# Transposing tokens as two f16 halves instead of one f32 tile

### What is the reference?

```python
xn = layernorm(x)                       # x: (8, 2048, 1024) f32, eps 1e-5
q, k, v = xn @ Wq.T, xn @ Wk.T, xn @ Wv.T      # 16 heads of 64
w = sigmoid(q @ k.T / 8);  w = w / (w.sum(-1) + 1e-6)
attn = (w @ v) @ Wo.T
gf = global_net(xn.mean(axis=1))        # gelu, gelu, sigmoid: one number per sequence
out = xn
for _ in range(3):
    tf = coupling_net(out)              # 1024-1024-512-256-1, gelu, sigmoid
    out = out + (0.1 + range_ * (0.7*gf + 0.3*tf - 0.5) * 2) * twist(out)
return x + attn + out
```

### Which lines change?

ScalarE normalises each tile twice, once into an f16 buffer (xth, the high half) and once into the f32 buffer as before. VectorE subtracts the two into an f16 low half (xtl), in the token layout. TensorE transposes eight f16 blocks of the high half and eight of the low half with an f16 identity, into the same PSUM tile read as f16, and the two copies out of PSUM (ScalarE high, VectorE low) are plain copies. The f32 identity is loaded and cast once. The rounds of scales cover tile 0, tile 1, tiles 2 and 3, and then four tiles each, in place of four rounds of four tiles. The order of the loads, of VectorE's and ScalarE's work at the start, and of transposes and values on TensorE (one tile ahead in place of two) moves with it.

```diff
--- before.py
+++ after.py
@@ -32,6 +32,8 @@
 
 QK_AHEAD = 16
 QK_FILL = [[2, 1, 3], [2, 1, 3], [0, 0, 0]]
+
+LN_GROUPS = [(0, 1), (1, 2), (2, 4), (4, 8), (8, 12), (12, 16)]
 
 KV = [1, 5, 10]
 
@@ -73,7 +75,7 @@
         C16 = C.bitcast(F16)
         wblk = [sbt("wblk0", [128, 1024]), sbt("wblk1", [128, 1024])]
         co = sbt("co", [128, 6 * FT])
-        ident = sbt("identb", [128, 128])
+        ident = sbt("identb", [128, 128], F16)
         bias = sbt("biasb", [128, 20])
         sc3 = sbt("sc3b", [128, 3])
         w4gc = sbt("w4gcb", [128, 4])
@@ -113,6 +115,9 @@
         lnv = sem("lnv")
         std_done = sem("std_done")
         xnt_done = sem("xnt_done")
...
         axn_done = sem("axn_done")
         xtp_done = sem("xtp_done")
         xhi_done = sem("xhi_done")
@@ -196,6 +201,9 @@
         w3_st = B[:, 4096:5120]
         gw2_sb = co[:, 0:1024]
         xnt = [B[:, 8192 + r * 1024: 9216 + r * 1024] for r in range(2)]
+        xth = [B16[:, 26624 + r * 2048: 27648 + r * 2048] for r in range(2)]
+        xtl = [B16[:, 27648 + r * 2048: 28672 + r * 2048] for r in range(2)]
+        id_st = B[:, 15360:15488]
         axn = B[:, 10240:11264]
         tmp = axn
         vst = [B[:, 11264 + r * 512: 11776 + r * 512] for r in range(4)]
@@ -245,12 +253,16 @@
         thg, coef_a, coef_b, coef_t = (small[:, 150 + i: 151 + i] for i in range(4))
         b4h, gb3h, inv_s, one = (small[:, 154 + i: 155 + i] for i in range(4))
         s_x, s_t, s_tn, b_p, b_m = (small[:, 160 + 16 * i: 176 + 16 * i] for i in range(5))
+        ps16 = [p.bitcast(F16) for p in ps]
         mvv = mv.rearrange("p (t k) -> p t k", t=4)
         abv = ab.rearrange("p (t k) -> p t k", t=NTT)
 
         def sums_upto(i):
 
             return (i // NKT) * 15 + max(i % NKT, 1)
+
+        def ln_group(t):
+            return [t < hi for _, hi in LN_GROUPS].index(True)
 
         def x_tile(t):
             return bass.AP(x_h, t * 128 * 1024, [[1024, 128], [1, 1024]])
@@ -297,13 +309,14 @@
 
         @block.sync
         def _(sp):
-            for t in range(4):
-                sp.dma_start(x_sb[t], x_tile(t)).then_inc(x_in[t], 16)
-                if t == 0:
-                    sp.dma_start(ident[:, :], ident_s.ap()).then_inc(ident_in, 16)
             for i in range(2):
+                sp.dma_start(x_sb[i], x_tile(i)).then_inc(x_in[i], 16)
+                if i == 0:
+                    sp.dma_start(id_st, ident_s.ap()).then_inc(ident_in, 16)
                 sp.dma_start(wv_st[0][:, i * 2048:(i + 1) * 2048].rearrange("p (k o) -> p k o", k=4),
                              v_cols(i)).then_inc(wv_in[i], 16)
+            for t in range(2, 4):
+                sp.dma_start(x_sb[t], x_tile(t)).then_inc(x_in[t], 16)
             for t in range(4, 8):
                 sp.dma_start(x_sb[t], x_tile(t)).then_inc(x_in[t], 16)
             sp.dma_start(bias[:, :], bias_s.ap()).then_inc(const_in, 16)
@@ -419,12 +432,17 @@
         def _(pe):
             def transposes(t):
 
-                pe.wait_ge(xnt_done, t + 1)
                 if t >= 2:
+                    pe.wait_ge(xhi_done, t - 1)
                     pe.wait_ge(xlo_done, t - 1)
+                pe.wait_ge(xth_done, t + 1)
                 for c in range(NCH):
-                    tp = pe.transpose(ps[t % 2][:, c * 128:(c + 1) * 128],
-                                      xnt[t % 2][:, c * 128:(c + 1) * 128], ident[:, :])
+                    pe.transpose(ps16[t % 2][:, c * 128:(c + 1) * 128],
+                                 xth[t % 2][:, c * 128:(c + 1) * 128], ident[:, :])
+                pe.wait_ge(xtl_done, t + 1)
+                for c in range(NCH):
+                    tp = pe.transpose(ps16[t % 2][:, 1024 + c * 128: 1152 + c * 128],
+                                      xtl[t % 2][:, c * 128:(c + 1) * 128], ident[:, :])
                 tp.then_inc(xtp_done, 1)
 
             def values(h, t):
@@ -434,6 +452,7 @@
                 if i >= 4:
                     pe.wait_ge(va_done, i - 3)
                 if h == 0:
+                    pe.wait_ge(xhi_done, t + 1)
                     pe.wait_ge(xlo_done, t + 1)
                 ts_ = slice(t * 128, (t + 1) * 128)
                 for kc in range(NCH):
@@ -505,13 +524,14 @@
                     mm.then_inc(a_done, 1)
 
 
-            pe.wait_ge(ident_in, 16)
+            pe.wait_ge(id_done, 1)
             transposes(0)
+            values(0, 0)
             transposes(1)
-            for t in range(NTT):
+            for t in range(1, NTT):
+                if t + 1 < NTT:
+                    transposes(t + 1)
                 values(0, t)
-                if t + 2 < NTT:
-                    transposes(t + 2)
             for t in range(NTT):
                 values(1, t)
 
@@ -715,41 +735,47 @@
 
             def stats(t):
 
-                g, r = t // 4, t % 4
+                g, r = ln_group(t), t % 4
                 dve.wait_ge(x_in[t % 8], 16 * (t // 8 + 1))
                 for h in range(2):
                     dve.bn_stats(bnst[:, r * 12 + h * 6: r * 12 + h * 6 + 6],
                                  x_sb[t % 8][:, h * 512:(h + 1) * 512]).then_inc(bn_done, 1)
                 dve.wait_ge(bn_done, 2 * (t + 1))
-                if g > 0 and r == 0:
+                if t == LN_GROUPS[g][0] and g > 0:
                     dve.wait_ge(lnv, 7 * g)
                 dve.bn_aggr(mv[:, 2 * r:2 * r + 2], bnst[:, r * 12:(r + 1) * 12]).then_inc(ag_done, 1)
 
             def scales(g):
 
-                gs = slice(4 * g, 4 * g + 4)
-                dve.wait_ge(ag_done, 4 * (g + 1))
-                dve.tensor_scalar(ve, mvv[:, :, 1], LN_EPS, None, ALU.add).then_inc(lnv, 1)
+                lo, hi = LN_GROUPS[g]
+                gs, m = slice(lo, hi), slice(lo % 4, lo % 4 + hi - lo)
+                dve.wait_ge(ag_done, hi)
+                dve.tensor_scalar(ve[:, m], mvv[:, m, 1], LN_EPS, None, ALU.add).then_inc(lnv, 1)
                 dve.wait_ge(std_done, g + 1)
-                dve.reciprocal(r0, std).then_inc(lnv, 1)
+                dve.reciprocal(r0[:, m], std[:, m]).then_inc(lnv, 1)
                 dve.wait_ge(lnv, 7 * g + 2)
-                dve.tensor_tensor(lt, r0, r0, ALU.mult).then_inc(lnv, 1)
+                dve.tensor_tensor(lt[:, m], r0[:, m], r0[:, m], ALU.mult).then_inc(lnv, 1)
                 dve.wait_ge(lnv, 7 * g + 3)
-                dve.tensor_tensor(lt, lt, ve, ALU.mult).then_inc(lnv, 1)
+                dve.tensor_tensor(lt[:, m], lt[:, m], ve[:, m], ALU.mult).then_inc(lnv, 1)
                 dve.wait_ge(lnv, 7 * g + 4)
-                dve.tensor_scalar(lt, lt, -0.5, 1.5, ALU.mult, ALU.add).then_inc(lnv, 1)
+                dve.tensor_scalar(lt[:, m], lt[:, m], -0.5, 1.5, ALU.mult, ALU.add).then_inc(lnv, 1)
                 dve.wait_ge(lnv, 7 * g + 5)
-                dve.tensor_tensor(rstd[:, gs], r0, lt, ALU.mult).then_inc(lnv, 1)
+                dve.tensor_tensor(rstd[:, gs], r0[:, m], lt[:, m], ALU.mult).then_inc(lnv, 1)
                 dve.wait_ge(lnv, 7 * g + 6)
-                dve.scalar_tensor_tensor(nmr[:, gs], mvv[:, :, 0], -1.0, rstd[:, gs],
+                dve.scalar_tensor_tensor(nmr[:, gs], mvv[:, m, 0], -1.0, rstd[:, gs],
                                          ALU.mult, ALU.mult).then_inc(lnv, 1)
 
+            def low_tokens(t):
+
+                dve.wait_ge(xnt_done, t + 1)
+                dve.tensor_tensor(xtl[t % 2], xnt[t % 2], xth[t % 2], ALU.subtract).then_inc(xtl_done, 1)
+
             def low_half(t):
 
                 ts_ = slice(t * 128, (t + 1) * 128)
-                dve.wait_ge(xhi_done, t + 1)
-                dve.tensor_tensor(xlv[:, :, ts_], ps[t % 2].ap().rearrange("p (c t) -> p c t", c=NCH),
-                                  xhv[:, :, ts_], ALU.subtract).then_inc(xlo_done, 1)
+                dve.wait_ge(xtp_done, t + 1)
+                dve.tensor_copy(xlv[:, :, ts_], ps16[t % 2][:, 1024:2048].rearrange(
+                    "p (c t) -> p c t", c=NCH)).then_inc(xlo_done, 1)
 
             def value_weights(i):
 
@@ -758,21 +784,32 @@
                 dve.tensor_tensor(wv_lo[h][:, ks], wv_st[h][:, ks], wv_hi[h][:, ks],
                                   ALU.subtract).then_inc(wvl_done, 1)
 
-            for t in range(4):
-                stats(t)
+            dve.wait_ge(ident_in, 16)
+            dve.tensor_copy(ident[:, :], id_st).then_inc(id_done, 1)
+            stats(0)
             scales(0)
             value_weights(0)
+            low_tokens(0)
             low_half(0)
+            stats(1)
+            scales(1)
             value_weights(1)
-            for t in range(4, NTT):
-                stats(t)
-                if t % 4 == 3:
-                    scales(t // 4)
-                if t > 4:
-                    low_half(t - 4)
-            for t in range(NTT - 4, NTT):
+            low_tokens(1)
+            stats(2)
+            stats(3)
+            scales(2)
+            for t in range(1, NTT):
+                if t + 1 < NTT:
```

(33 more changed lines are left out.)

### Where does the old version spend its time?

One profiled execution on the slowest core, in us unless ns is written; L12 is line 12 of the kernel. 1 busy time (PEld: TensorE's weight loads), 2 busy tenths in 40 slices (PEclk: granted clock), 3 DMA queues, 4 the chain that ended last, 5 costly groups with the idle time before them and its releaser, 6 DMA issues.

```text
span 2214.4 us, 38369 instructions; the slowest of 8 cores (2184.3 to 2214.4 us)
## 1 busy us (share of the span) xinstructions
PE 2167.2 (98%) x13940; PEld 1141.3 (52%) x13940; DVE 1305.6 (59%) x1537; ACT 958.8 (43%) x1508; POOL 36.9 (2%) x19
## 2 busy tenths in 40 slices
PE   6999999999999999999999999999999999999999
PEld 3444557687777777777874333333333333333444
DVE  5420452635354444444436999988888888888322
ACT  3421112434343443434435665565666566665111
POOL 2300000000000000000000000000000000000000
PEclk9889999999999999999999999999999999999999
DMA  8141330101010101000041020201010102000332
GB/s 244 66 148 53 98 84 6 38 17 35 6 44 6 35 8 42 16 25 15 16 134 29 20 77 20 58 1 58 1 58 1 58 1 77 1 1 1 95 95 95
DMA packets 72694, 104.25 MB, mean 47 GB/s; under 512 B 3776, under 2 KB 54080, under 8 KB 70464
## 3 DMA queue, kind: packets, MB, share of 16 engines
q1 hardware_dynamic: 72512, 101.80, 15.3%
HBM read 68.24 MB, written 33.55 MB: 46 GB/s over the span
## 4 chain that ended last, share of the span: by engine, by line
PE 86%; DVE 9%; issue 3%; ACT 1%; DMA 0%; DVEq 0%; SPq 0%; ACTq 0%
PE accp L645 16%; DVE slotA L1083 5%; PE sc L468 5%; PE sc L470 5%; PE sc L469 5%; PE sc L630 4%; PE sc L502 4%; PE sc L503 4%; PE sc L504 4%; PE sc L634 4%; PE sc L632 4%; PE sc L702 3%; PE sc L704 2%; PE sc L706 2%; PE sc L572 2%
## 5 line engine op out<-in xcount | busy, mean ns | idle before, releaser
L1299 ACT ACTIVATE slotC<-sc 128x1024 f32<-128x1024 f32 x342 | 336.1, 1024 | 215.3 <-PE sc L635 188.7
L1083 DVE TENSOR_TENSOR slotA<-slotA,slotC 128x1024 f32<-128x1024 f32 x300 | 367.3, 1224 | 32.5 <-ACT slotC L1299 3.4
L645 PE MATMUL accp<-slotC 128*64 128x512 f32 x684 | 327.9, 602 | 0.0
L647 PE MATMUL accp<-slotC 128*64 128x512 f32 x684 | 327.9, 602 | 0.0
L914 DVE TENSOR_TENSOR slotB<-slotB 128x512 f16<-128x512 f32 x168 | 115.7, 689 | 237.0 <-ACT slotB L1231 236.5
L1299 ACT ACTIVATE wblk<-sc 128x1024 f32<-128x1024 f32 x170 | 168.5, 1025 | 107.3 <-PE sc L635 93.6
L630 PE MATMUL sc<-slotC 64*128 64x512 f16 x512 | 195.1, 381 | 1.9 <-ACT co L1283 1.0
L631 PE MATMUL sc<-slotC 64*128 64x512 f16 x512 | 195.2, 381 | 0.0
L468 PE MATMUL sc<-slotA,slotB 128*128 128x512 f16 x512 | 194.9, 381 | 0.0
L469 PE MATMUL sc<-slotA,slotB 128*128 128x512 f16 x512 | 194.8, 380 | 0.0
L470 PE MATMUL sc<-slotA,slotB 128*128 128x512 f16 x512 | 194.8, 380 | 0.0
(11 more groups left out here) (213 smaller groups left out, 4530.0 us busy)
## 6 DMA issues: line engine op xcount, KB each, us to landing
qk_d<-slotB SPq DMA_DIRECT2D x64, 256.0 KB, 3.2
slotC<-qk_d SPq DMA_DIRECT2D x16, 1024.0 KB, 8.3
slotB<-x SPq DMA_DIRECT2D x16, 512.0 KB, 7.9
v_d<-slotB SPq DMA_DIRECT2D x32, 256.0 KB, 2.4
slotC<-v_d SPq DMA_DIRECT2D x8, 1024.0 KB, 13.5
slotA<-x SPq DMA_DIRECT2D x16, 512.0 KB, 5.1
out<-slotA SPq DMA_DIRECT2D x16, 512.0 KB, 3.7
slotB<-w SPq DMA_DIRECT2D x9, 512.0 KB, 7.1
```

Source lines behind the costliest of these rows:

```text
L645: pe.matmul(acc_b[0:64, :], v[:, kt * 128: kt * 128 + 64], w[:, 0:512], start=(kt == 0), stop=(kt == NKT - 1))
L647: pe.matmul(acc_b[64:128, :], v[:, kt * 128 + 64: kt * 128 + 128], w[:, 512:1024], start=(kt == 0), stop=(kt == NKT - 1)).then_inc(av_done, 1)
L1083: dve.tensor_tensor(acc, acc, sig[i % 6], ALU.add).then_inc(asum_done, 1)
L1299: act.activation(sig[i % 6], ps[i % 3][:, :], AF.Sigmoid, scale=0.125).then_inc(sig_done, 1)
```

### How long did it take before?

| what | value |
|---|---|
| time, median of 3 | 2288.48 us (2195.09 to 2484.51) |
| the profiled execution's own time | 2216.01 us |
| its span, slowest core (core 3) | 2214.4 us |
| spans of the 8 cores | 2184.3 to 2214.4 us |
| mean granted TensorE clock, core 0 / core 3 | 0.996 / 0.982 |
| TensorE busy, share of the span | 2167.2 us, 98% |
| VectorE busy | 1305.6 us, 59% |
| ScalarE busy | 958.8 us, 43% |
| GpSimd busy | 36.9 us, 2% |
| chain that ended last | TensorE 86%, VectorE 9%, waiting for issue 3% |

### Faster or slower?

Run time went up by 1.1%.

| | before | after |
|---|---|---|
| median of 17 timings | 2195.53 us | 2231.24 us |
| lowest timing | 2192.42 us | 2205.47 us |
| ratio after / before | | 1.0107, 95% interval 1.007 to 1.0144 |
| profiled execution | 2216.01 us | 2224.68 us |
| mean granted clock, slowest core | 0.982 | 0.980 |

The kernel became 1% slower. The ratio leaves out timings in which one die's clock was down for long; what is left still holds shorter stretches at 0.81, and the two profiles show them on different cores (2 and 3 before, 0 and 1 after).

What follows compares the result with a forecast made beforehand. TensorE was taken to bound the first 150 us once started; unchanged TensorE work and a start costing about 7 us (0.3%), set beside 2216 us profiled and 2195.09 us lowest before, gave 2212 us, range 2190 to 2300.

Steps and rivals of the forecast that it cites:

- Should stay hidden: First 150 us: the extra ScalarE pass and VectorE subtraction per tile fit in those engines' free half, adding no time.
- The start: First tiles: first value matmul at 20.6 us against 23.25, tile 1's values near 38 against 30.55; about 7 us lost.
- The earlier start: Tile 0: its statistics alone suffice, scales some 4 us sooner, first value matmul at 20.6 us; gain lost again by tile 1.
- Sixteen f16 blocks for eight f32 blocks: TensorE's transposes: twice as many blocks at half the time each come out even with 1.22 us per f32 group.
- The rival: TensorE's transposes: weight loads hold the sixteen blocks, costing 23 us; 2260 us with longer 0.81; slower by over 2%: chance 0.05.
- The predicted sum: Whole kernel: earlier first values and later tile 1 values together lose about 7 us, 0.3%.

### Why was the prediction wrong?

**Main cause.** The change lengthens each tile's way to its transposes by a second ScalarE pass of 1.23 us and a VectorE subtraction of 1.22 us, in an order where TensorE has only one tile in hand. TensorE waits for them, and each core at full clock loses 13 us of the first stage, against the 7 us that the prediction had. Shown by leaving the two steps out: with the same order, sixteen blocks and plain copies, the stage's first value half ended at 120.8 us, against 132.9 us with them and 119.8 us before, and the kernel's ratio to before was 1.0017 (interval 0.9991 to 1.0042, on another chip) in place of 1.0107. That run left the low half of the tokens out of its result.

**"Should stay hidden" was the step that failed.** The prediction counted busy time: half of VectorE's and ScalarE's time was free, so the extra pass and subtraction would not show. They had the time, but not in time. A round of scales for four tiles comes just ahead of its first tile, and the tile's way then runs through everything. The round for tiles 4 to 7 after the change, one core, timeline:

```profile
46.78 0.16 DVE L765 SCALAR_TENSOR_TENSOR small<-small 128x4 f32<-128x4 f32 x1
47.15 1.24 ACT L1154 ACTIVATE slotB<-slotB,small 128x1024 f16<-128x1024 f32 x1 [1.82 <-DVE small L765]
48.29 1.23 ACT L1156 ACTIVATE slotB<-slotB,small 128x1024 f32<-128x1024 f32 x1
48.79 0.61 PE L440 MATMUL sc<-identb,slotB 128*128 128x128 f16 x8
...
49.62 1.23 DVE L771 TENSOR_TENSOR slotB<-slotB 128x1024 f16<-128x1024 f32 x1 [2.68 <-ACT slotB L1156]
...
50.99 0.61 PE L444 MATMUL sc<-identb,slotB 128*128 128x128 f16 x8 [1.60 <-DVE slotB L771]
```

The scales were ready at 46.9 us, the low half at 50.9; TensorE had finished the high half's transposes and stood 1.60 us, with the next value block behind it in its order. This came at each of the three later rounds and cost 2 us each: 6 us that the prediction didn't have. Before, the values had two tiles' transposes ahead of them and one pass of 1.24 us on the way, and from the first value matmul on TensorE's waits came to 0.8 us, 0.55 of them right ahead of that matmul.

**The start was right in path, and in size partly by luck.** The prediction added up VectorE's work in order and put tile 1's values near 38 us against 30.55, a loss of 7 us. They began at 36.14 us against 30.48, 5.7 us late. The end of tile 1's block was 7.05 us late only because 1.4 us came on top, from matmuls at half clock (granted 0.50) behind the idle stretch, 428 ns apart in place of 216; the prediction had no such term. The first value matmul came at 19.13 us (20.6 predicted). The earlier start was lost again, as it said. With the two steps left out, tile 1's copy started at 36.57 us, 0.65 behind before, so the loss at the start hangs on them too. The half clock was no cost of its own: with TensorE kept busy there by matmuls nobody reads, tile 1's block ended 1.6 us sooner, counted from the first value matmul, TensorE waited that much longer at the next round, and the stage ended at 133.6 us.

**Sixteen f16 blocks for eight f32 blocks were even**, as predicted. In the steady state at full clock eight f32 blocks took 0.87 us from their first to the next value matmul, sixteen f16 blocks 0.89 us (core 4, before and after):

```profile
35.66 1.04 PE L426 MATMUL sc<-identb,slotB 128*128 128x128 f32 x8
36.53 0.38 PE L443 MATMUL accp<-slotC,slotA 128*128 128x512 f16 x1
```

```profile
56.77 0.61 PE L440 MATMUL sc<-identb,slotB 128*128 128x128 f16 x8
...
57.66 0.38 PE L462 MATMUL sc<-slotC,slotA 128*128 128x512 f16 x1
```

The rival, that weight loads hold the blocks (23 us), did not happen.

**Order and longer way together.** The f16 halves with the old order lost 5.1 us of the stage, the new order with f32 transposes 4.4 us, the new order with sixteen blocks but without the two steps 0.9 us, and the whole change 13.0. So the two steps cost 5 us in the old order and 12 in the new. That the order took away the lead which would have covered them is a reading of this, not a separate measurement.

**The size of the median.** The predicted sum was 7 us; the waits are 13 us a core, and at like clock the kernels differ by 12.2 us (first timings) and 10.9 us (timed again on another chip), 0.5 to 0.6%. The rest of the measured 1.07% is stretches of some 160 us at 0.81 on a pair of cores: 7 of the 11 timings in the ratio had one after, 1 of 13 before. In the second timing 6 of 7 of the kernel before had them too, so the change isn't needed for them; whether it made them more frequent in the first is open. Two cores of one execution after the change, one with a stretch and one without (windows; PEclk is third from the end):

```profile
70.00:90.00 20.00, 20.00 (x114) 10.14 (x113) 7.38 (x17) 11.57 (x13) 7.95 (x4) 0.81 0.30 93
```

```profile
70.00:90.00 20.00, 18.42 (x121) 9.73 (x120) 9.25 (x20) 11.80 (x14) 10.02 (x3) 1.00 0.35 93
```

In 20 us the first did 114 TensorE instructions without a gap, the second 121 with gaps of 1.6 us.

### What carries over to other kernels?

Free busy time on a helper engine hides added work only where the bounding engine has enough of its own work in hand; count the latency from the last shared input (here the scales) to the first instruction that needs the result, and compare it with the work that the bounding engine has left to do meanwhile. When a change both lengthens that way and takes a tile of lead away, price the two together. And move a step that two engines share on both of them: VectorE's half of a round, moved alone, made the stage end 7 us later.

### What did the runs show of the hardware?

GpSimd's running sum slowed down without any change to it: 2387 ns before, 3272 ns after (f32, 128x1024; before, then after, core 4).

```profile
L416 POOL TENSOR_TENSOR slotB<-slotB 128x1024 f32<-128x1024 f32 x14 | 33.4, 2387 | 49.4 <-ACT slotB L1116 49.4
```

```profile
L429 POOL TENSOR_TENSOR slotB<-slotB 128x1024 f32<-128x1024 f32 x14 | 45.8, 3272 | 47.8 <-ACT slotB L1156 47.8
```

Each sum starts 0.1 us after VectorE's subtraction of the same tile, as both wait for the same pass, and is longer by about what is left of it (3.34 us in place of 2.35). Once the order was the other way, and the subtraction took 2.37 us in place of 1.23, ending 1.1 us behind the sum:

```profile
37.72 2.35 POOL L429 TENSOR_TENSOR slotB<-slotB 128x1024 f32<-128x1024 f32 x1 [0.31 <-ACT slotB L1156]
...
38.77 2.37 DVE L771 TENSOR_TENSOR slotB<-slotB 128x1024 f16<-128x1024 f32 x1
```

With f32 transposes in the new order, where the subtraction reads PSUM, the sums took 2350 ns. The Trainium skill, "SBUF — State Buffer", section "Who interferes with whom", has this: a VectorE instruction with two SBUF inputs and a GpSimd instruction that reads SBUF share a port, and whichever comes second waits. The traces agree, with 1.0 us more on the sum or 1.1 us on the subtraction. Behind that subtraction VectorE went from one piece of work to the next up to the scales of tiles 4 to 7, so the 1.1 us are most likely part of that round's wait; no run takes them away alone.
